# A graph layer kernel: one operand of VectorE's wide products read from PSUM in place of SBUF

## The chip, the cores and the metric

The kernel runs on one core of one Trainium2 chip. Engines: TensorE (PE; its weight loads are PEld), VectorE (DVE), ScalarE (ACT), GpSimd (POOL), SyncE (SP). The metric is the device time of one launch in microseconds (us).

## The reference, cut to what matters

Two layers of a graph network over 6250 nodes with 256 features and E = 206250 edges, sorted by target node `dst`:

```
# layer 0: a table of x @ W[r] for all 16 relations, gathered by edge, summed by node
proj = einsum('ni,rio->rno', feat, W)
m    = (proj[etypes, src_idx] + bias) * norm_per_edge
out  = segment_sum(m, dst_idx)            # once forward (Wf), once backward (Wb)
x    = layernorm(x + 2*(x @ loop) + self_bias + forward + backward)
# layer 1: attention over the incoming edges
z      = x @ W.T
logits = z[src] @ a_src + z[dst] @ a_dst + e_feat @ a_e
e      = leaky_relu(logits, 0.2)
ex     = exp(e - segment_max(e, dst)[dst])
h_out  = segment_sum(ex / segment_sum(ex, dst)[dst] * z[src], dst)
x      = layernorm(x + h_out)
```

## The kernel before

The nodes are padded to 49 tiles of 128. Each layer is a gather of table rows by edge, followed by a product with a 0/1 matrix on TensorE, which sums the 128 gathered rows into the 128 nodes of a tile.

Stages, each a block of its own, in order of time:

1. **Preparation** (to about 770 us). TensorE projects `table_f` (x times all `Wf`) while VectorE counts and ranks the edges.
2. **Forward gather** (`ahead_of`, about 770 to 3130 us). GpSimd gathers rows of `table_f`, 128 rows to an indirect DMA (L1014), two of them to a group. A ring of six buffers (`RING`) holds six groups. For each group ScalarE copies the row numbers to `index` (L970), VectorE makes the 0/1 matrix `match` (L1063), TensorE multiplies it with the gathered rows (L1196), and VectorE adds the sums to `acc_f` (L1074). 18 groups make a lap. Beside that TensorE projects `table_b`, one tile of 8 blocks in a lap (L1215); ScalarE copies each block from PSUM (L977); SP stores it. In the first 25 laps VectorE also sorts the edges by their source: three groups make a batch, and for each batch it makes `off_hot` and `blk_hot` (L1099, L1100, a comparison of the steps 0 to 127 in `iota_h` with numbers in `drawn`) and two `val_hot` (L1105, `off_hot` times `drawn`), all in fp16. There are 6 batches in a lap and 150 in all. GpSimd writes the sorted runs back (L1023), twice in a lap.
3. **Backward gather** (`behind`, about 3137 to 5400 us). The same with `table_b` (L1409, L1376, L1450, L1551, L1461). In the first 33 laps VectorE also forms the products of the edge features with the vector `a_edge`: 25 edges a partition at a time (125 x 1600 elements), a multiplication (L1485) and a reduction (L1489), twice in a lap and 66 times in all.
4. **Attention** (`four`, about 5540 to 7900 us). GpSimd gathers rows of `z_table` (L1811), four gathers to a group and six groups to a turn. VectorE, TensorE and ScalarE work on older groups, each step a fixed number of groups behind (`staggered`). ScalarE's `add_dst` adds the target's term to the transposed edge terms in `ps_v` and writes `raw` (L1840); VectorE's `new_max` turns `raw` into `logit` with the leaky step, max(0.2 raw, raw) (L1886), and takes its maximum (L1889). Then come `prob`, its transposition, and the sums (L1845, L1938, L1851, L1949, L1912).
5. **Layer norm** of the result.

Each engine runs its own program in the order written; engines wait for each other on semaphores. No scheduler reorders anything. GpSimd's gather of a group waits for `staged` (the row numbers), which ScalarE writes when the buffer of the ring is free (`summed`).

The lines that the steps below touch most:

```
L1090  steps:  iota_h[0:EDGE_ROWS, 0:wide] ... .to_broadcast([EDGE_ROWS, SUB, wide // 2, 2])
L1099  dve.tensor_tensor(off_hot[q], steps(RUN), values(bank, 1, k, RUN), ALU.is_equal)
L1100  dve.tensor_tensor(blk_hot[q], steps(P),   values(bank, 0, k, P),   ALU.is_equal)
L1485  dve.tensor_tensor(feat[half], feat[half], a_edge.unsqueeze(1).to_broadcast(...), ALU.mult)
L1840  act.activation(raw, ps_v, ACT.Identity, bias=s_dst)
L1886  dve.scalar_tensor_tensor(logit, raw, ALPHA, raw, ALU.mult, ALU.max)
```

Of the kernel before, what the change touches and what calls it, by code (L numbers as in the profile page):

```python
# [26 lines left out]
P = 128  # L27
# [6 lines left out]
ALU = mybir.AluOpType  # L34
ACT = mybir.ActivationFunctionType
AX = mybir.AxisListType

EDGE_ROWS = 125
# [13 lines left out]
BANKS = 4  # L52
STRIP = LAP * RING
SUM_BANKS = 3
PROJ_BANKS = 3
ROW = 260
COUNT = 256
DENOM = 257
# [19 lines left out]
def gnn(nc, x_pad, xT_pad, src, dst, edge_attr, edge_type, Wf, Wb, loop_weight, forward_bias,  # L78
# [54 lines left out]
    with ExitStack() as whole:  # L133
# [726 lines left out]
        with ExitStack() as two:  # L860
# [19 lines left out]
            with ExitStack() as ahead_of:  # L880
# [16 lines left out]
                ps_sum = psum("ps_sum_f", [P, SUM_BANKS, 512], ahead_of)  # L897
                ps_table = psum("ps_table", [P, PROJ_BANKS, 512], ahead_of)
                ps_sort = psum("ps_sort", [P, 2, 512], ahead_of)
                drawn_made = sem("drawn_made")  # L900
                off_made = sem("off_made")
                hot_made = sem("hot_made")
# [145 lines left out]
                def _(dve):  # L1048
# [3 lines left out]
                    for q in range(RING):  # L1052
                        dve.sem_inc(added[q], 1)
                    dve.sem_inc(hot_used, 2)
                    dve.wait_ge(cleared, 2)
                    dve.wait_ge(slots_landed, 16)

                    def match_group(turn, q):
# [28 lines left out]
                        return drawn[:, bank, field, k * SUB:(k + 1) * SUB, :].unsqueeze(2).to_broadcast([EDGE_ROWS, SUB, wide // 2, 2])  # L1087

                    def steps(wide):
                        return iota_h[0:EDGE_ROWS, 0:wide].rearrange("p (v w) -> p v w", w=2).unsqueeze(1)\  # L1090
                            .to_broadcast([EDGE_ROWS, SUB, wide // 2, 2])

                    def by_two(tile):
# [179 lines left out]
            with ExitStack() as behind:  # L1273
# [16 lines left out]
                shares = sem("shares")  # L1290
                prepared = sem("prepared")
                ps_turn = psum("ps_turn", [P, GC, 512], behind)
                feat_all = sb("feat_b", [P, 2, PIECE, ED], scope=behind)
                feat = feat_all[0:EDGE_ROWS, :, :, :]
                feature = sb("feature", [EDGE_ROWS, EC], scope=behind)
# [104 lines left out]

                @block.gpsimd
                def _(pool):
                    pool.wait_ge(cleared, 3)

                    def gather(turn, q):
                        pool.wait_ge(staged[q], turn + (turn0 + 1))
                        pool.nop(nofuse=True)
                        for u in range(GROUP_M):
                            pool.indirect_dma_start(  # L1409
                                gathered[:, q, u, 0:D], None, rows_of_b,  # L1410
                                bass.IndirectOffsetOnAxis(ap=index[:, q, u:u + 1], axis=0)).then_inc(landed[q], 16)

                    def one_lap(lap, late=False):
                        for m in range(STRIP):
                            gather(lap * LAP + m // RING, m % RING)
                            if isinstance(lap, int) and lap == FEAT_LAPS + 2 and m < GC:
                                if m == 0:
                                    pool.wait_ge(plain_stored, 16)
                                pool.indirect_dma_start(
                                    rows_a[:, m, :], None, plain.ap(),  # L1420
                                    bass.IndirectOffsetOnAxis(ap=at_a[:, m:m + 1], axis=0)).then_inc(a_rows_landed, 16)

                    def rest():
                        for m in range(2 * RING):
                            gather(LAPS * LAP + m // RING, m % RING)

                    laps(pool, one_lap, rest)
                    for q in range(RING):
                        pool.wait_ge(landed[q], LANDED_BEFORE[2])

                @block.vector
                def _(dve):
# [6 lines left out]
                    dve.wait_ge(shares, 3)  # L1439
                    dve.wait_ge(loop_landed, 16 * (KC + 2))  # L1440
                    dve.wait_ge(a_landed, 16)
                    dve.wait_ge(cleared, 4)
                    dve.wait_ge(slots_landed, 32)

                    def match_group(turn, q):
# [36 lines left out]
                    def dot(lap, half, part):  # L1482
                        if part == 0:
                            dve.wait_ge(feat_loaded[half], lap * 16 + 16)
                            dve.tensor_tensor(feat[:, half, :, :], feat[:, half, :, :],  # L1485
                                              a_edge[:, :].unsqueeze(1).to_broadcast([EDGE_ROWS, PIECE, ED]), ALU.mult).then_inc(multiplied, 1)
                        else:
                            dve.wait_ge(multiplied, lap * 2 + (half + 1))
                            dve.tensor_reduce(feature[:, bass.ds(lap * 2 * PIECE + half * PIECE, PIECE)], feat[:, half, :, :],  # L1489
                                              AX.X, ALU.add).then_inc(reduced, 1)  # L1490
# [256 lines left out]
            with ExitStack() as four:  # L1747
# [8 lines left out]
                probT = s4("probT", [P, 2, SIZE])  # L1756
                v_edge = s4("v_edge", [P, RING, GROUP])
                s_dst = s4("s_dst", [P, RING])
                top = s4("top", [P, RING])
                neg_max = s4("neg_max", [P, RING])  # L1760
                drop = s4("drop", [P, RING])
# [55 lines left out]
                @block.scalar  # L1817
                def _(act):
                    for q in range(RING):
                        act.sem_inc(probT_made[q], 1)  # L1820

                    def stage(turn, q):

                        act.wait_ge(summed[q], turn + (turn0 + 1))
                        there = bass.ds(turn * (RING * GROUP) + q * GROUP, GROUP)
                        act.activation(index[:, q, :], slots_sb_a[:, there, 1], ACT.Copy).then_inc(staged[q], 1)
                        at = act.value_load(owner_sb_a[0:1, bass.ds(turn * RING + q, 1)], min_val=0, max_val=(NT - 1) * ROW)
                        act.activation(s_dst[:, q:q + 1], acc_b[:, bass.ds(at + S_DST, 1)], ACT.Copy)

                    def add_v(turn, q):  # L1830

                        act.wait_ge(v_made, turn * RING + (q + 1))
                        for u in range(GROUP):
                            last = act.activation(spread_e[:, q, u, :], spread_e[:, q, u, :], ACT.Identity,  # L1834
                                                  bias=v_edge[:, q, u:u + 1])
                        last.then_inc(spread_made, 1)

                    def add_dst(turn, q):
                        act.wait_ge(v_turned, turn * RING + (q + 1))
                        act.activation(raw[:, q % 2, :], ps_v[:, q % 2, :], ACT.Identity,  # L1840
                                       bias=s_dst[:, q:q + 1]).then_inc(raw_made, 1)

                    def to_prob(turn, q):
                        act.wait_ge(maxed[q], turn + 1)
                        act.activation(prob[:, q % 2, :, :].rearrange("p u e -> p (u e)"), logit[:, q % 2, :], ACT.Exp,  # L1845
                                       bias=neg_max[:, q:q + 1])
                        act.activation(shrink[:, q:q + 1], drop[:, q:q + 1], ACT.Exp).then_inc(prob_made, 1)  # L1847

                    def copy_probT(turn, q):
                        act.wait_ge(prob_turned, turn * RING + (q + 1))  # L1850
                        act.activation(probT[:, q % 2, :], ps_p[:, q % 2, :], ACT.Copy).then_inc(probT_made[q], 1)  # L1851

                    staggered(act, [(add_v, 4), (to_prob, 5), (add_dst, 4), (stage, 0), (copy_probT, 5)])

                @block.vector
                def _(dve):
# [24 lines left out]
                    def new_max(turn, q):  # L1881
                        at = kept[q] = owner_of(turn, q)
                        old = acc_b[:, bass.ds(at + NEG_MAX, 1)]

                        dve.wait_ge(raw_made, turn * RING + (q + 1))
                        dve.scalar_tensor_tensor(logit[:, q % 2, :], raw[:, q % 2, :], ALPHA, raw[:, q % 2, :],  # L1886
                                                 ALU.mult, ALU.max).then_inc(logit_made[q], 1)
                        dve.wait_ge(logit_made[q], turn + 1)
                        dve.tensor_reduce(top[:, q:q + 1], logit[:, q % 2, :], AX.X, ALU.max).then_inc(top_made, 1)  # L1889
                        dve.wait_ge(top_made, turn * RING + (q + 1))  # L1890

                        if q:
                            dve.wait_ge(maxed[q - 1], turn + 1)
                        elif not isinstance(turn, int) or turn:
                            dve.wait_ge(maxed[RING - 1], turn)
                        dve.scalar_tensor_tensor(neg_max[:, q:q + 1], top[:, q:q + 1], -1.0, old, ALU.mult, ALU.min)\
                            .then_inc(lowered, 1)
                        dve.wait_ge(lowered, turn * RING + (q + 1))
                        dve.tensor_tensor(drop[:, q:q + 1], neg_max[:, q:q + 1], old, ALU.subtract).then_inc(dropped, 1)
                        dve.wait_ge(dropped, turn * RING + (q + 1))  # L1900
                        dve.tensor_scalar(old, neg_max[:, q:q + 1], 1.0, None, ALU.mult).then_inc(maxed[q], 1)  # L1901
# [146 lines left out]
```

## Time and profile before

| | us |
|---|---|
| median of 3 runs | 8034.91 (8033.56 to 8052.65) |
| the profiled execution, its own time | 8022.86 |
| its span, first to last instruction | 8021.0 |
| POOL busy in the span | 5278.3 (66%) |
| PE busy | 5533.4 (69%) |
| DVE busy | 4303.5 (54%) |
| ACT busy | 2428.8 (30%) |

Busy time is counted over the whole span, and the stages have different limits, so the shares say little by themselves. What sets the time of a stage is read from that stage: which engine runs through it without a wait for another one.

### The profile page before, as it was taken

How to read it: one execution, taken by the hardware profiler on the slowest of the kernel's cores; microseconds unless marked ns; L12 is line 12 of the kernel's file. 1: busy time of each engine (PE TensorE's matmuls, PEld its weight loads, DVE VectorE, ACT ScalarE, POOL GpSimd, SP SyncE). 2: the span in 40 equal slices, each digit the busy share in tenths (PEclk: the TensorE clock that was granted, in tenths of full speed). 3: DMA queues.
4: the chain of work that ended last, by engine and by line, in shares of the span. 5: the costliest groups of instructions: out<-in, count | busy, mean ns of one | idle time of the engine just before them, and what ended most of it. 6: DMA issues, size and time to landing. Idle time of an engine off the chain costs nothing. (4 is left out here: it accounts for less than half of the span.)

```text
span 8021.0 us, 108378 instructions
## 1 busy us (share of the span) xinstructions
PE 5533.4 (69%) x19514; PEld 3543.0 (44%) x19514; DVE 4303.5 (54%) x12358; ACT 2428.8 (30%) x7359; POOL 5278.3 (66%) x5387
## 2 busy tenths in 40 slices
PE   7998877777777776566665667765666666666663
PEld 3443544444444443333333344434555555555552
DVE  8861555555433333454445444336666666666666
ACT  2332111111111111000000000005666666666663
POOL 0001777777777775777777777754777777777771
PEclk9999999999999997666667666667999999999986
DMA  4444444444444547555555543352333333333344
GB/s 156 156 185 158 144 134 138 138 140 139 145 155 155 154 156 130 143 140 143 139 143 142 143 127 110 111 86 68 104 103 105 103 104 103 103 103 104 104 99 62
DMA packets 431683, 1017.16 MB, mean 127 GB/s; under 512 B 161112, under 2 KB 227032, under 8 KB 406405
## 3 DMA queue, kind: packets, MB, share of 16 engines
q0 software_dynamic: 255552, 698.40, 33.9%
q1 hardware_dynamic: 119266, 187.63, 6.8%
q10 hardware_dynamic: 56800, 130.45, 4.5%
q8 instruction: 18, 0.29, 0.0%
q14 instruction: 47, 0.39, 0.0%
HBM read 791.00 MB, written 225.08 MB: 127 GB/s over the span
## 5 line engine op out<-in xcount | busy, mean ns | idle before, releaser
L1014 POOL DMA_INDIRECT gathered_f<-table_f,index x1716 | 1701.8, 992 | 726.3 <-issue 473.1
L1811 POOL DMA_INDIRECT gathered_z<-z_table,index x1824 | 1770.8, 971 | 587.5 <-issue 472.0
L1409 POOL DMA_INDIRECT gathered_b<-table_b,index x1716 | 1697.8, 989 | 578.2 <-issue 475.9
L1551 PE MATMUL ps_sum_b<-gathered_b,match_b 128*128 128x257 f32 x3432 | 1362.8, 547 | 848.6 <-DMA gathered_b<-table_b,index 711.1
L1551 PEld LDWEIGHTS ps_sum_b<-gathered_b,match_b 128*128 128x128 f32 x3432 | 847.4, 268 | 1350.9 <-DMA gathered_b<-table_b,index 824.8
L1196 PE MATMUL ps_sum_f<-gathered_f,match_f 128*128 128x257 f32 x3432 | 995.0, 420 | 596.3 <-DMA gathered_f<-table_f,index 551.0
L1949 PE MATMUL ps_o<-gathered_z,probT 128*128 128x258 f32 x3648 | 1057.1, 441 | 378.4 <-ACT probT L1851 378.4
L1196 PEld LDWEIGHTS ps_sum_f<-gathered_f,match_f 128*128 128x128 f32 x3432 | 645.6, 202 | 1003.3 <-DMA gathered_f<-table_f,index 599.6
L1074 DVE TENSOR_TENSOR acc_f<-acc_f,ps_sum_f 128x257 f32 x858 | 363.7, 424 | 1232.3 <-PE ps_sum_f L1196 1205.0
L1461 DVE TENSOR_TENSOR acc_b<-acc_b,ps_sum_b 128x257 f32 x858 | 363.4, 424 | 1217.4 <-PE ps_sum_b L1551 1194.1
L1949 PEld LDWEIGHTS ps_o<-gathered_z,probT 128*128 128x128 f32 x3648 | 743.8, 214 | 587.3 <-issue 325.3
L1376 ACT ACTIVATE index<-slots_sb_b 128x2 uint32 (+1 forms) x858 | 174.0, 203 | 2069.2 <-PE ps_sum_b L1551 2062.2
L1215 PE MATMUL ps_table<-acc_b,xT 128*128 128x512 f32 x1568 | 786.0, 627 | 18.6 <-DMA xT<-in_xT_pad_dram 18.6
L751 PE MATMUL ps_proj<-acc_b,xT 128*128 128x512 f32 x1568 | 681.7, 598 | 58.2 <-DMA xT<-in_xT_pad_dram 50.1
L1938 PE MATMUL ps_p<-ident,prob 128*128 128x128 f32 x1824 | 302.5, 290 | 413.8 <-ACT shrink L1847 413.2
L970 ACT ACTIVATE index<-slots_sb_f 128x2 uint32 (+1 forms) x858 | 173.9, 203 | 1347.0 <-PE ps_sum_f L1196 1325.0
L1834 ACT ACTIVATE spread_e<-spread_e,v_edge 128x128 f32<-128x128 f32 x1824 | 576.9, 390 | 7.9 <-DVE v_edge L1879 7.9
L1845 ACT ACTIVATE prob<-logit,neg_max 128x512 f32<-128x512 f32 x456 | 329.1, 722 | 781.5 <-DVE acc_b L1901 781.5
L751 PEld LDWEIGHTS ps_proj<-acc_b,xT 128*128 128x128 f32 x1568 | 301.1, 192 | 437.1 <-issue 367.7
L1886 DVE SCALAR_TENSOR_TENSOR logit<-raw 128x512 f32<-128x512 f32 x456 | 325.7, 714 | 290.3 <-issue 286.3
L1215 PEld LDWEIGHTS ps_table<-acc_b,xT 128*128 128x128 f32 x1568 | 321.3, 205 | 256.0 <-issue 210.4
L1450 DVE TENSOR_SCALAR match_b<-iota,slots_sb_b 128x128 f32<-128x128 f32 x1716 | 427.6, 302 | 7.7 <-issue 7.5
(260 smaller groups left out, 5917.5 us busy)
## 6 DMA issues: line engine op xcount, KB each, us to landing
table_f<-acc_b ACTq DMA_DIRECT2D x98, 1024.0 KB, 4.2
table_b<-acc_b SPq DMA_DIRECT2D x98, 1024.0 KB, 4.7
feat_b<-in_edge_attr_dram SPq DMA_DIRECT2D x66, 781.2 KB
gathered_z<-z_table,index POOLq DMA_INDIRECT x1824, 2.8
gathered_f<-table_f,index POOLq DMA_INDIRECT x1716, 2.8
gathered_b<-table_b,index POOLq DMA_INDIRECT x1716, 2.9
slots_sb_a<-sorted_f SPq DMA_DIRECT2D x456, 8.0 KB
z_table<-z_row SPq DMA_DIRECT2D x49, 129.0 KB, 2.2
```

Source lines behind the costliest of these rows:

```text
L751: last = nc.tensor.matmul(ps_proj[:, g % BANKS, :], xT[:, buf, k, :], w_rel[:, k, r0:r0 + 512 // D, :], start=(k == 0), stop=(k == KC - 1))
L1014: pool.indirect_dma_start(gathered[:, q, u, 0:D], None, rows_of_f, bass.IndirectOffsetOnAxis(ap=index[:, q, u:u + 1], axis=0)).then_inc(la ...
L1074: dve.tensor_tensor(acc_f[:, bass.ds(at, COUNT + 1)], acc_f[:, bass.ds(at, COUNT + 1)], ps_sum[:, q % SUM_BANKS, 0:COUNT + 1], ALU.add).th ...
L1196: last = nc.tensor.matmul(ps_sum[:, q % SUM_BANKS, 0:COUNT + 1], match[:, q, u, :], gathered[:, q, u, 0:COUNT + 1], start=(u == 0), stop=( ...
L1215: last = nc.tensor.matmul(ps_table[:, g % PROJ_BANKS, :], xT[:, 0, k, :], w_rel[:, k, r0:r0 + 512 // D, :], start=(k == 0), stop=(k == KC ...
L1409: pool.indirect_dma_start(gathered[:, q, u, 0:D], None, rows_of_b, bass.IndirectOffsetOnAxis(ap=index[:, q, u:u + 1], axis=0)).then_inc(la ...
L1450: last = dve.tensor_scalar(match[:, q, u, :], iota[:, :], slots_sb_b[:, there, 1], None, ALU.is_equal)
L1461: dve.tensor_tensor(acc_b[:, bass.ds(at, COUNT + 1)], acc_b[:, bass.ds(at, COUNT + 1)], ps_sum[:, q % SUM_BANKS, 0:COUNT + 1], ALU.add).th ...
L1551: last = nc.tensor.matmul(ps_sum[:, q % SUM_BANKS, 0:COUNT + 1], match[:, q, u, :], gathered[:, q, u, 0:COUNT + 1], start=(u == 0), stop=( ...
L1811: pool.indirect_dma_start(gathered[:, q, u, 0:DENOM + 1], None, z_table.ap(), bass.IndirectOffsetOnAxis(ap=index[:, q, u:u + 1], axis=0)). ...
L1834: last = act.activation(spread_e[:, q, u, :], spread_e[:, q, u, :], ACT.Identity, bias=v_edge[:, q, u:u + 1])
L1949: last = nc.tensor.matmul(ps_o[:, q % (RING // 2), 0:DENOM + 1], probT[:, q % 2, u * P:(u + 1) * P], gathered[:, q, u, 0:DENOM + 1], start ...
```

## The change

Three instructions of VectorE that read two tensors from SBUF read one of them from PSUM instead.

- **Steps.** A new PSUM bank `ps_steps` gets a copy of `iota` (fp32) at the start of the forward gather. `off_hot` and `blk_hot` compare with it in place of `iota_h` (fp16, SBUF). `val_hot` is left as it is, with both inputs in SBUF. PSUM has eight banks; to have one free, the projection of `table_b` goes over two banks of `ps_table` in place of three (`PROJ_BANKS`), so block g waits for ScalarE's copy of block g - 2 in place of g - 3.
- **Feature products.** `a_edge` is copied once into a part of `ps_turn`, a PSUM tensor that isn't used before the products are done, and the multiplication reads it there.
- **Leaky step.** The logit is max(v + s, 0.2 v + 0.2 s). ScalarE now writes the second term into `raw` (scale 0.2, bias `s_low`), and VectorE takes v from `ps_v`, adds `s_dst` and takes the maximum with `raw`. ScalarE makes `s_low` (0.2 times the target's term) with one more small instruction for each group.

The counts of `cleared` rise by the two copies.

```diff
-PROJ_BANKS = 3
+PROJ_BANKS = 2
...
+                ps_steps = psum("ps_steps", [P, 512], ahead_of)[:, 0:P]
...
-                    dve.wait_ge(cleared, 2)
+                    dve.tensor_copy(ps_steps, iota[:, :]).then_inc(cleared, 1)
+                    dve.wait_ge(cleared, 3)
...
                     def steps(wide):
-                        return iota_h[0:EDGE_ROWS, 0:wide].rearrange("p (v w) -> p v w", w=2).unsqueeze(1)\
+                        return ps_steps[0:EDGE_ROWS, 0:wide].rearrange("p (v w) -> p v w", w=2).unsqueeze(1)\
                             .to_broadcast([EDGE_ROWS, SUB, wide // 2, 2])
...
+                ps_edge = ps_turn[0:EDGE_ROWS, 0, 0:ED]
...
-                    dve.wait_ge(cleared, 4)
+                    dve.tensor_copy(ps_edge, a_edge[:, :]).then_inc(cleared, 1)
+                    dve.wait_ge(cleared, 6)
...
                             dve.tensor_tensor(feat[:, half, :, :], feat[:, half, :, :],
-                                              a_edge[:, :].unsqueeze(1).to_broadcast([EDGE_ROWS, PIECE, ED]), ALU.mult).then_inc(multiplied, 1)
+                                              ps_edge.unsqueeze(1).to_broadcast([EDGE_ROWS, PIECE, ED]), ALU.mult).then_inc(multiplied, 1)
...
                         act.activation(s_dst[:, q:q + 1], acc_b[:, bass.ds(at + S_DST, 1)], ACT.Copy)
+                        act.activation(s_low[:, q:q + 1], acc_b[:, bass.ds(at + S_DST, 1)], ACT.Copy, scale=ALPHA)
...
                         act.activation(raw[:, q % 2, :], ps_v[:, q % 2, :], ACT.Identity,
-                                       bias=s_dst[:, q:q + 1]).then_inc(raw_made, 1)
+                                       bias=s_low[:, q:q + 1], scale=ALPHA).then_inc(raw_made, 1)
...
-                        dve.scalar_tensor_tensor(logit[:, q % 2, :], raw[:, q % 2, :], ALPHA, raw[:, q % 2, :],
-                                                 ALU.mult, ALU.max).then_inc(logit_made[q], 1)
+                        dve.scalar_tensor_tensor(logit[:, q % 2, :], ps_v[:, q % 2, :], s_dst[:, q:q + 1], raw[:, q % 2, :],
+                                                 ALU.add, ALU.max).then_inc(logit_made[q], 1)
```

No instruction changes its place. ScalarE's stream in the attention stage, one group, before (`raw` is `add_dst`, `index` and `s_dst` are the staging of a later group, `probT` the copy of the turned probabilities):

```order
L1840 ACTIVATE raw<-ps_v,s_dst 128x512
L1826 ISA
L1826 ACTIVATE index<-slots_sb_a 128x4
L1827 ISA
L1827 TENSOR_LOAD owner_sb_a
L1827 ISA x2
L1828 ISA
L1828 ACTIVATE s_dst<-acc_b 128x1
L1851 ACTIVATE probT<-ps_p 128x512
```

The same group in the changed kernel:

```order
L1846 ACTIVATE raw<-ps_v,s_low 128x512
L1831 ISA
L1831 ACTIVATE index<-slots_sb_a 128x4
L1832 ISA
L1832 TENSOR_LOAD owner_sb_a
L1832 ISA x2
L1833 ISA
L1833 ACTIVATE s_dst<-acc_b 128x1
L1834 ACTIVATE s_low<-acc_b 128x1
L1857 ACTIVATE probT<-ps_p 128x512
```

One instruction, `s_low`, stands behind `index` and ahead of `probT`.

## Rows read from the trace of the kernel before

**Rows 1.** Groups of instructions: the gathers. Columns: count | busy us, mean ns | idle before.

```profile
L1811 POOL DMA_INDIRECT gathered_z<-z_table,index x1824 | 1770.8, 971 | 587.5 <-issue 472.0 <-ACT index L1826 115.5
L1014 POOL DMA_INDIRECT gathered_f<-table_f,index x1716 | 1701.8, 992 | 726.3 <-issue 473.1 <-ACT index L970 253.2
L1409 POOL DMA_INDIRECT gathered_b<-table_b,index x1716 | 1697.8, 989 | 578.2 <-issue 475.9 <-ACT index L1376 102.3
```

**Rows 2.** Waits of POOL: total us, times, longest us.

```profile
POOL gathered_f L1014 <- ACT index L970: 253.2, 165, 182.9
```

**Rows 3.** Busy time of L1014 in two stretches: 21 laps that sort, 17 later ones.

```profile
871.00:1938.00 1067.00, 777.25 (x757) 0.96 0.44 138
2281.00:3050.00 769.00, 579.60 (x613) 0.92 0.52 152
```

**Rows 4.** Timeline, forward gather, at a `blk_hot`: start us, duration us, engine, line.

```profile
1291.89 0.88 DVE L1100 TENSOR_TENSOR blk_hot<-iota_h,drawn 125x1408 f16<-125x1408 f16 x1
1291.99 1.60 POOL L1014 DMA_INDIRECT gathered_f<-table_f,index  x1 [0.30 <-issue]
```

**Rows 5.** Timeline, forward gather, at the two `val_hot` of a batch.

```profile
1303.20 0.95 DVE L1105 TENSOR_TENSOR val_hot<-off_hot,drawn 125x704 f16<-125x704 f16 x2
1303.29 1.25 POOL L1014 DMA_INDIRECT gathered_f<-table_f,index  x1 [0.30 <-ACT index L970]
```

**Rows 6.** Timeline, backward gather: a product of the features, then a reduction.

```profile
3159.08 1.82 DVE L1485 TENSOR_TENSOR feat_b<-feat_b,a_edge_b 125x1600 f32<-125x1600 f32 x1
3160.16 1.56 POOL L1409 DMA_INDIRECT gathered_b<-table_b,index  x1 [0.30 <-ACT index L1376]
...
3163.04 1.82 DVE L1489 TENSOR_REDUCE feature<-feat_b 125x25 f32<-125x1600 f32 x1
3163.27 0.95 POOL L1409 DMA_INDIRECT gathered_b<-table_b,index  x1 [0.30 <-issue]
```

**Rows 7.** Timeline, attention, at a leaky step.

```profile
5560.94 0.69 DVE L1886 SCALAR_TENSOR_TENSOR logit<-raw 128x512 f32<-128x512 f32 x1 [0.50 <-issue]
5561.15 1.31 POOL L1811 DMA_INDIRECT gathered_z<-z_table,index  x1 [0.30 <-issue]
```

**Rows 8.** Timeline, attention, at an addition that reads one tensor from PSUM.

```profile
6001.88 0.48 DVE L1912 SCALAR_TENSOR_TENSOR acc_b<-acc_b,shrink,ps_o 128x258 f32 x1
6002.04 0.95 POOL L1811 DMA_INDIRECT gathered_z<-z_table,index  x1 [0.30 <-issue]
```

**Rows 9.** Groups of instructions: durations on the other lines of the sum.

```profile
L1023 POOL DMA_INDIRECT runs<-merged,run_now x50 | 56.1, 1122 | 15.2 <-issue 14.6 <-ACT index L970 0.6
L1099 DVE TENSOR_TENSOR off_hot<-iota_h,drawn 125x704 f16<-125x704 f16 x150 | 78.7, 525 | 6.7
L1100 DVE TENSOR_TENSOR blk_hot<-iota_h,drawn 125x1408 f16<-125x1408 f16 x150 | 133.0, 886 | 0.0
L1105 DVE TENSOR_TENSOR val_hot<-off_hot,drawn 125x704 f16<-125x704 f16 x300 | 143.5, 520 | 0.0
L1485 DVE TENSOR_TENSOR feat_b<-feat_b,a_edge_b 125x1600 f32<-125x1600 f32 x66 | 120.3, 1823 | 0.0
L1886 DVE SCALAR_TENSOR_TENSOR logit<-raw 128x512 f32<-128x512 f32 x456 | 325.7, 714 | 290.3 <-issue 286.3 <-ACT raw L1840 4.0
L1912 DVE SCALAR_TENSOR_TENSOR acc_b<-acc_b,shrink,ps_o 128x258 f32 x456 | 220.5, 483 | 152.1 <-PE ps_o L1949 95.5 <-issue 45.8
L1074 DVE TENSOR_TENSOR acc_f<-acc_f,ps_sum_f 128x257 f32 x858 | 363.7, 424 | 1232.3 <-PE ps_sum_f L1196 1205.0 <-issue 25.3
L1828 ACT ACTIVATE s_dst<-acc_b 128x1 f32 x456 | 87.8, 193 | 9.5 <-issue 2.2
L977 ACT ACTIVATE acc_b<-ps_table 128x512 f32<-128x512 f32 x392 | 234.1, 597 | 627.8 <-PE ps_table L1215 627.8
```

**Rows 10.** Busy us of PE, PEld, DVE, ACT, POOL: 21 laps that sort; attention.

```profile
871.00:1938.00 1067.00, 803.30 (x3572) 495.32 (x3571) 611.59 (x1806) 177.22 (x546) 823.93 (x799) 0.96 0.44 138
5697.00:7653.00 1956.00, 1296.57 (x6144) 995.33 (x6144) 1282.56 (x4225) 1284.62 (x3840) 1488.04 (x1537) 0.93 0.39 104
```

More of the change, by code:

```diff
@@ L1402, in _ @@
                 def _(pool):
-                    pool.wait_ge(cleared, 3)
+                    pool.wait_ge(cleared, 4)
                     def gather(turn, q):
@@ L1758, in gnn @@
                 s_dst = s4("s_dst", [P, RING])
+                s_low = s4("s_low", [P, RING])
                 top = s4("top", [P, RING])
```

## The prediction

> **What bounds the kernel now.** I read the groups of gathers first, then where GpSimd (POOL) waits, then the timelines around long gathers. In the three gather stages POOL holds the pace. Its 5256 gathers take 5170 us, and nearly all idle time ahead of them is "issue", about 0.30 us for each instruction [rows 1]: time in which it waits for nobody. What is put down to ScalarE's `index` is 253.2 us in the forward gather, of which 182.9 is one wait at the start of that stage [rows 1, 2]. So a gather costs what it takes plus 0.30 us, and a microsecond off POOL is a microsecond off the kernel, until another engine is late.
>
> How long should a gather take? In the later laps of the forward gather 613 take 579.60 us, 0.9455 us each; in the laps that sort, 757 take 777.25 us, 1.027 each [rows 3]. The work of a gather is the same in both, so something holds it while VectorE sorts. Over whole stages the surplus above 0.9455 is 1701.8 - 1622.5 = 79.3 us forward, 1697.8 - 1622.5 = 75.3 backward, 1770.8 - 1724.6 = 46.2 in attention [rows 1], 201 us in all.
>
> The timelines show what holds it. A gather that starts just after `blk_hot` takes 1.60 us and ends 0.82 after `blk_hot` does (1293.59 against 1292.77) [rows 4]. One that starts 1.08 into a feature product takes 1.56 and ends 0.82 after it [rows 6]. One that starts 0.21 into the leaky step takes 1.31 and ends 0.83 after it [rows 7]. One that starts 0.09 into the first of two `val_hot` takes 1.25 [rows 5]: the two rows are shown as one, and 0.52 [rows 9] after 1303.20 the first ends, 0.82 ahead of the gather's end. Each of these instructions reads two tensors from SBUF. Length isn't the cause: a gather that starts 0.23 into a 1.82 us reduction, which reads one tensor, takes 0.95 [rows 6]. Nor is it the kind of instruction: L1912 reads one tensor from SBUF, one from PSUM and a scalar from SBUF, and a gather that starts 0.16 into it takes 0.95 [rows 8]. So a gather that starts while VectorE reads two SBUF tensors waits for the end of that instruction and then needs some 0.82 us more.
>
> Laid beside VectorE's rows by this pattern (end of the gather 0.82 after the end of the instruction), the held gathers sort into:
> - 66 at feature products, 69.5 us over 0.946 (of the 75.3);
> - 90 at leaky steps, 42.0 us (of the 46.2);
> - 100 at `off_hot` and `blk_hot`, 48.4 us, and 97 at `val_hot`, 23.9 us (together 72.3 of the 79.3);
> - 21 of the 50 run writes, which average 1.122 us [rows 9], at `off_hot` and `blk_hot`, 6.7 us.
>
> **The change part by part.**
>
> *Feature products.* `a_edge` comes from PSUM, so one SBUF input is left, in the form of L1074, a tensor_tensor of one SBUF and one PSUM tensor. Gain 69.5 us. The duration stays near 1.82: L1074 takes 424 ns for 257 elements, and from there to 1823 for 1600 [rows 9] the step is 1.04 ns an element, with or without PSUM.
>
> *Leaky step.* Inputs become `ps_v`, a scalar and `raw`, the mix of L1912. Gain 42.0 us. Its price: L1912 takes 483 ns for 258 elements, and 254 more at 1.04 make about 748, against 714 now [rows 9], so 456 x 0.034 = 16 us more of VectorE. ScalarE gets 456 `s_low` like `s_dst`, 193 ns each [rows 9], 88 us. I cost both at nothing: in 1956 us of attention VectorE is busy 1283 and ScalarE 1285, POOL 1488 and for the rest issuing [rows 10]. `s_low` stands behind `index` on ScalarE, so it doesn't delay the staging of its own group; `probT`, queued behind it, comes 0.19 later, and TensorE's sums with it. The ring holds the groups in between. Without that cover the two would cost 16 + 88 = 104 us.
>
> *Sorting.* `off_hot` and `blk_hot` keep one SBUF input, `drawn`. Gain 48.4 + 6.7 = 55.1 us, with bounds 0 and that, and I take the whole, since the pattern is that of the other two. But here VectorE pays. At 704 elements fp16 takes 525 ns and at 1408 it takes 886, 0.51 ns an element [rows 9]; no row shows fp16 compared with fp32 in PSUM. It lies between no change and the fp32 rate of L1074, which gives 424 + 447 x 1.04 = 0.89 us for `off_hot` and 424 + 1151 x 1.04 = 1.62 for `blk_hot`. I take the upper end, as L1074 is the nearest row with PSUM and fp32: 0.365 + 0.734 = 1.10 us for a batch, 165 us for 150.
>
> The Trainium skill speaks against the change here: its page VectorE: DVE Perf Modes, section The perf-mode tier table, has `tensor_tensor` at twice the rate for 16-bit operands in SBUF and at the plain rate for any operand in PSUM. By it the 165 us are paid; by the other end of the bounds nothing is.
>
> Are the 165 us hidden? In 21 laps that sort VectorE is busy 611.59 of 1067 us [rows 10], and 21 x 6 x 1.10 = 139 make it 750 of some 1010, about 74%. A batch, three groups, is 611.59 / 126 = 4.85 us of VectorE now and 5.95 then, against six gathers of 0.95 + 0.30, 7.5 us. The steps aren't even: the addition (0.42 [rows 9]), `off_hot` and `blk_hot` come in one group, 0.42 + 0.89 + 1.62 = 2.9 us against 2.5, and the next group's `match` is queued behind them on VectorE, with TensorE waiting for it. So that `match` can be late by up to 1 us, and the two lighter groups behind it catch up. POOL runs groups ahead by the ring of six, and TensorE waits for the gathered rows, so a late microsecond there doesn't reach POOL. I cost it at nothing; uncovered it is up to 165 us.
>
> *`val_hot`* isn't changed. Its 23.9 us may move, since gathers and VectorE meet at new offsets. A pair holds one gather by some 0.3 us at most ([rows 5]: 1.25 against 0.95), so the 150 pairs cost between 0 and 45 us. I leave it at 23.9.
>
> *Two banks.* Block g waits for the copy of block g - 2. Blocks come at every second group, 5 us apart, and a copy takes 0.597 us and itself waits for TensorE (627.8 us idle) [rows 9]. Nothing; without that cover 392 x 0.6 = 234 us. The two copies into PSUM at the stage starts, 128 and 64 elements, are below the 0.42 of L1074 each: under 1 us, I take 0.6.
>
> *Sum.* 69.5 + 42.0 + 55.1 - 0.6 = 166 us. The profiled execution took 8022.86, so 7857; the median of the runs shown is 12 us above it, 8034.9, so **7869 us**.
>
> **The rivals.**
>
> *VectorE's longer steps eat the sorting's gain.* If late `match` or late additions do reach POOL in the laps that sort, these laps stay as long as they are: 7869 + 55 = 7924. For: the group with `blk_hot` outlasts a pair of gathers. Against: a quarter of idle time is left.
>
> *Attention becomes bound by its chain.* If the later `probT` and the longer leaky step delay the ring by as much as POOL gains, 7869 + 42 = 7911. For: 115.5 us there are waits for `index`. Against: spread over 274 waits that is 0.42, hardly more than the 0.30 of "issue".
>
> *Not what it says: the hold stays with one SBUF input*, when the operands stand the other way round (PSUM first, SBUF second), which only `off_hot`, `blk_hot` and the leaky step have. Then the longer `blk_hot` holds 121 gathers for up to 0.73 us more each: 8035 - 69.5 + 88 = 8054, slower if the feature product too is held (8123). It decides as soon as one gather that starts inside a PSUM-fed `blk_hot` takes over 1.6 us. Against: L1912. The Trainium skill, page SBUF — State Buffer, section Who interferes with whom, sees contention with GpSimd only for two SBUF inputs or the two-port modes, whichever way round; by it the hold is gone.
>
> *Slower: VectorE becomes the bound of the sorting laps.* Were its additional 165 us fully exposed, 8035 + 165 - 111.5 = 8088. This decides from the point at which its work in a lap passes the lap; it stands at 74% by the sum above.
>
> **How the numbers follow.** Forecast 0.85; sorting's gain eaten 0.06; attention's chain 0.04; hold stays 0.03; VectorE the bound 0.02. About 0.3%, 24 us, is what a measurement here can tell from no change. Faster 0.95, same 0.01, slower 0.04. The forecast's own range is 7845 (no hold at `val_hot`) to 7890 (45 us there); with 5 us for the spread of runs below, and up to the two cheap rivals above, 7840 to 7925.
>
> **What would show it.** Right: gathers of the backward stage and of attention average 0.946 us, those of the sorting laps about 0.97, with the surplus only at `val_hot`; `blk_hot` at 1.62 and `off_hot` at 0.89; POOL's waits for `index` unchanged. Wrong: gathers of 1.3 us and more inside `blk_hot`, the products or the leaky step (the hold stays); waits of POOL for `index` that grow in the sorting laps or in attention (VectorE or ScalarE late); a wait of TensorE for the copies of L977 (two banks).

## The result, and the profile after

| | before | after |
|---|---|---|
| median, us | 8043.78 (4 runs, 8033.56 to 8057.72) | 7838.57 (4 runs, 7836.62 to 7842.65) |
| profiled execution, us | 8022.86 | 7842.65 |
| span, us | 8021.0 | 7840.8 |
| POOL busy, us | 5278.3 | 5106.2 |
| DVE busy, us | 4303.5 | 4472.8 |
| ACT busy, us | 2428.8 | 2441.2 |

The ratio is 0.9744 with a 95% interval of [0.9726, 0.9763]: faster by 2.6%. The forecast was 7869 us with a range of 7840 to 7925, so the direction and the mechanism held and the median came out 1.4 us below the range. Between the two profiled executions the gain is 180.2 us; between the medians it is 205.

The gathers of the changed kernel, as groups of instructions (count | busy us, mean ns | idle before), answer to [rows 1]:

```profile
L1816 POOL DMA_INDIRECT gathered_z<-z_table,index x1824 | 1728.7, 948 | 587.2 <-issue 463.0 <-ACT index L1831 124.2
L1015 POOL DMA_INDIRECT gathered_f<-table_f,index x1716 | 1644.2, 958 | 725.1 <-issue 476.9 <-ACT index L971 248.2
L1412 POOL DMA_INDIRECT gathered_b<-table_b,index x1716 | 1632.0, 951 | 573.6 <-issue 471.7 <-ACT index L1379 101.9
```

The same number of gathers takes 42.1, 57.6 and 65.8 us less. The idle time ahead of them hardly moved (587.5 to 587.2, 726.3 to 725.1, 578.2 to 573.6), so POOL waits no longer than before, and what it saves is saved in the span.

The groups of the instructions that were changed, and of the run writes, against [rows 9]:

```profile
L1892 DVE SCALAR_TENSOR_TENSOR logit<-ps_v,s_dst,raw 128x512 f32<-128x512 f32 x456 | 342.4, 751 | 285.0 <-issue 282.9 <-ACT raw L1846 2.1
...
L1102 DVE TENSOR_TENSOR blk_hot<-ps_steps,drawn 125x1408 f16<-125x1408 f32 x150 | 242.1, 1614 | 0.0
...
L978 ACT ACTIVATE acc_b<-ps_table 128x512 f32<-128x512 f32 x392 | 234.0, 597 | 624.8 <-PE ps_table L1217 624.8
...
L1107 DVE TENSOR_TENSOR val_hot<-off_hot,drawn 125x704 f16<-125x704 f16 x300 | 143.1, 518 | 0.0
...
L1101 DVE TENSOR_TENSOR off_hot<-ps_steps,drawn 125x704 f16<-125x704 f32 x150 | 133.0, 886 | 6.7
...
L1489 DVE TENSOR_TENSOR feat_b<-feat_b,ps_turn 125x1600 f32<-125x1600 f32 x66 | 119.7, 1814 | 0.0
...
L1834 ACT ACTIVATE s_low<-acc_b 128x1 f32 x456 | 85.9, 188 | 0.0
...
L1024 POOL DMA_INDIRECT runs<-merged,run_now x50 | 49.5, 989 | 15.2 <-issue 15.2
```

`blk_hot` went from 886 to 1614 ns and `off_hot` from 525 to 886 (forecast 1.62 and 0.89), the leaky step from 714 to 751 (forecast 748), the feature product stayed. So VectorE is busy 169 us longer, and POOL 172 us less.

Four pairs of rows answer to [rows 4 to 7] (start us, duration us, engine, line). They stand at a `blk_hot` of the changed kernel, at a `val_hot` pair, at a feature product and at a leaky step:

```profile
1289.34 1.61 DVE L1102 TENSOR_TENSOR blk_hot<-ps_steps,drawn 125x1408 f16<-125x1408 f32 x1
1289.51 0.95 POOL L1015 DMA_INDIRECT gathered_f<-table_f,index  x1 [0.30 <-issue]
...
1299.21 0.95 DVE L1107 TENSOR_TENSOR val_hot<-off_hot,drawn 125x704 f16<-125x704 f16 x2
1299.72 1.26 POOL L1015 DMA_INDIRECT gathered_f<-table_f,index  x1 [0.30 <-issue]
...
3091.66 1.81 DVE L1489 TENSOR_TENSOR feat_b<-feat_b,ps_turn 125x1600 f32<-125x1600 f32 x1
3091.88 0.94 POOL L1412 DMA_INDIRECT gathered_b<-table_b,index  x1 [0.31 <-issue]
...
5900.56 0.75 DVE L1892 SCALAR_TENSOR_TENSOR logit<-ps_v,s_dst,raw 128x512 f32<-128x512 f32 x1 [0.65 <-issue]
5900.63 0.95 POOL L1816 DMA_INDIRECT gathered_z<-z_table,index  x1 [0.30 <-issue]
```

A gather that starts 0.17 into the longer `blk_hot`, 0.22 into the product or 0.07 into the leaky step now takes 0.95 us. `val_hot`, which still reads two SBUF tensors, still holds one (1.26). Both operand orders are among these: `blk_hot` has PSUM first, the product PSUM second. The other rows of the two traces say the same. In the kernel before, 201 gathers start 0.06 us or more into `off_hot`, `blk_hot`, a product or a leaky step and 0.15 us or more ahead of its end, and every one takes over 0.98 us. In the changed kernel 349 start so, and the longest takes 0.97.

The busy time of PE, PEld, DVE, ACT and POOL in the same 21 laps that sort, against the first line of [rows 10]:

```profile
861.00:1873.00 1012.00, 794.83 (x3565) 498.82 (x3564) 739.25 (x1799) 176.77 (x545) 769.25 (x797) 0.95 0.47 145
```

The laps take 1012 us in place of 1067, and VectorE is busy 739 of them, 73% (forecast 74%).

### The profile page after: what moved, and what is told of

It is laid out like the page before. It is cut to its first block and busy times, and to the rows that moved or that the text cites. A ratio compares the mean times of both kernels' runs of the same rounds, so it can differ in the third digit from the quotient of the medians.

```text
span 7840.8 us, 108835 instructions
## 1 busy us (share of the span) xinstructions
PE 5485.2 (70%) x19514; PEld 3530.4 (45%) x19514; DVE 4472.8 (57%) x12360; ACT 2441.2 (31%) x7815; POOL 5106.2 (65%) x5387
## 5 line engine op out<-in xcount | busy, mean ns | idle before, releaser
L1015 POOL DMA_INDIRECT gathered_f<-table_f,index x1716 | 1644.2, 958 | 725.1 <-issue 476.9
L1816 POOL DMA_INDIRECT gathered_z<-z_table,index x1824 | 1728.7, 948 | 587.2 <-issue 463.0
L1412 POOL DMA_INDIRECT gathered_b<-table_b,index x1716 | 1632.0, 951 | 573.6 <-issue 471.7
L1555 PE MATMUL ps_sum_b<-gathered_b,match_b 128*128 128x257 f32 x3432 | 1328.8, 537 | 808.0 <-DMA gathered_b<-table_b,index 582.4
L1955 PE MATMUL ps_o<-gathered_z,probT 128*128 128x258 f32 x3648 | 1040.9, 435 | 388.3 <-ACT probT L1857 388.3
L1892 DVE SCALAR_TENSOR_TENSOR logit<-ps_v,s_dst,raw 128x512 f32<-128x512 f32 x456 | 342.4, 751 | 285.0 <-issue 282.9
```

The lines of the kernel that those rows point to most:

```text
L1015: pool.indirect_dma_start(gathered[:, q, u, 0:D], None, rows_of_f, bass.IndirectOffsetOnAxis(ap=index[:, q, u:u + 1], axis=0)).then_inc(la ...
L1412: pool.indirect_dma_start(gathered[:, q, u, 0:D], None, rows_of_b, bass.IndirectOffsetOnAxis(ap=index[:, q, u:u + 1], axis=0)).then_inc(la ...
L1555: last = nc.tensor.matmul(ps_sum[:, q % SUM_BANKS, 0:COUNT + 1], match[:, q, u, :], gathered[:, q, u, 0:COUNT + 1], start=(u == 0), stop=( ...
L1816: pool.indirect_dma_start(gathered[:, q, u, 0:DENOM + 1], None, z_table.ap(), bass.IndirectOffsetOnAxis(ap=index[:, q, u:u + 1], axis=0)). ...
L1955: last = nc.tensor.matmul(ps_o[:, q % (RING // 2), 0:DENOM + 1], probT[:, q % 2, u * P:(u + 1) * P], gathered[:, q, u, 0:DENOM + 1], start ...
```

## The experiments

The theory: POOL sets the pace of the three gather stages, and a gather that starts while VectorE reads two tensors from SBUF is held until that instruction ends. Each experiment is told with the length of a stage from its first gather to its last, and with the *surplus* of its gathers (and of the run writes) over 0.946 us each, both taken from the rows of its trace.

### One edit alone, three times

The kernel before with the steps alone from PSUM (and the two banks that this needs):

```diff
-PROJ_BANKS = 3
+PROJ_BANKS = 2
...
-                        return iota_h[0:EDGE_ROWS, 0:wide].rearrange("p (v w) -> p v w", w=2).unsqueeze(1)\
+                        return ps_steps[0:EDGE_ROWS, 0:wide].rearrange("p (v w) -> p v w", w=2).unsqueeze(1)\
```

> The kernel before with the first edit alone: steps from PSUM, table_b projected over two banks. Theory (gathers are held by instructions that read two SBUF tensors, and POOL sets the pace): the forward gather stage gets shorter by the 55 us that off_hot and blk_hot cost POOL, plus 0 to 20 from val_hot, which meets the gathers at new offsets; time 0.68 to 0.93% below the kernel before; the two other gather stages as before. Rival (VectorE's 165 us come through): less than 30 us, and POOL waits for index in the sorting laps.

Measured: ratio 0.9917 [0.9901, 0.9934]. The forward stage took 2261.0 us against 2325.2 in the first profile of the kernel before; `val_hot` cost 10.4 us in place of 23.9.

The feature product alone:

```diff
-                                              a_edge[:, :].unsqueeze(1).to_broadcast([EDGE_ROWS, PIECE, ED]), ALU.mult).then_inc(multiplied, 1)
+                                              ps_edge.unsqueeze(1).to_broadcast([EDGE_ROWS, PIECE, ED]), ALU.mult).then_inc(multiplied, 1)
```

> The kernel before with the second edit alone: a_edge read from PSUM. Theory: the backward gather stage gets shorter by 66 to 70 us and its gathers average 0.951 us, nothing else moves; time 0.82 to 0.88% below the kernel before. Rival (a long VectorE instruction holds the gathers whatever it reads): no change, gathers at 0.989.

Measured: ratio 0.9912 [0.9895, 0.9928]. The backward stage took 2173.5 us against 2240.8, 67.3 less.

The leaky step alone:

```diff
-                                       bias=s_dst[:, q:q + 1]).then_inc(raw_made, 1)
+                                       bias=s_low[:, q:q + 1], scale=ALPHA).then_inc(raw_made, 1)
...
-                        dve.scalar_tensor_tensor(logit[:, q % 2, :], raw[:, q % 2, :], ALPHA, raw[:, q % 2, :],
-                                                 ALU.mult, ALU.max).then_inc(logit_made[q], 1)
+                        dve.scalar_tensor_tensor(logit[:, q % 2, :], ps_v[:, q % 2, :], s_dst[:, q:q + 1], raw[:, q % 2, :],
+                                                 ALU.add, ALU.max).then_inc(logit_made[q], 1)
```

> The kernel before with the third edit alone: the leaky step from ps_v, with s_low. Theory: the attention stage gets shorter by 42 us, every turn of 24 gathers at 30.0 to 30.1 us; time 0.5 to 0.55% below the kernel before. Rival (the chain of ScalarE and VectorE gets late): under 20 us, with POOL waiting for index in attention longer than 115 us in all.

Measured: ratio 0.993 [0.9913, 0.9946]. The attention stage took 2304.7 us, 42.5 less than in the first profile of the kernel before, but the whole kernel gained 0.70%, 56 us, and the edge of the interval (0.54%) only just meets what was expected. That was the first sign that 42 us is not what the leaky step usually costs. The gathers of the three, as groups:

```profile
L1813 POOL DMA_INDIRECT gathered_z<-z_table,index x1824 | 1803.8, 989 | 584.4 <-issue 481.9 <-ACT index L1828 102.5
...
L1015 POOL DMA_INDIRECT gathered_f<-table_f,index x1716 | 1644.3, 958 | 725.4 <-issue 475.8 <-ACT index L971 249.7
```

These two lines, attention and forward, are of the kernel with the steps alone. Its forward gathers average 958 ns, as in the changed kernel. Its attention, which the edit doesn't touch, took 1803.8 us of gathers, where [rows 1] has 1770.8. The expectation that the two other stages stay as before was missed there; the section on the executions of the kernel before tells why. The kernels with the feature product alone and the leaky step alone:

```profile
L1410 POOL DMA_INDIRECT gathered_b<-table_b,index x1716 | 1632.8, 951 | 573.6 <-issue 475.7 <-ACT index L1377 97.9
```

```profile
L1812 POOL DMA_INDIRECT gathered_z<-z_table,index x1824 | 1728.4, 948 | 586.8 <-issue 464.1 <-ACT index L1827 122.7
```

Each edit takes the holds of its own stage and no others. 0.83 + 0.88 + 0.70 makes 2.4%, against 2.6% for all three; with intervals of about 0.17 each way the difference says nothing.

### What was costed at nothing

```diff
-PROJ_BANKS = 3
+PROJ_BANKS = 2
...
+                    dve.tensor_copy(ps_steps, iota[:, :]).then_inc(cleared, 1)
...
+                        act.activation(s_low[:, q:q + 1], acc_b[:, bass.ds(at + S_DST, 1)], ACT.Copy, scale=ALPHA)
```

> The kernel before with only what was costed at nothing: two banks for the projection of table_b, the copy of iota into PSUM (read by nobody) and ScalarE's s_low (read by nobody). Theory: within 0.1% of the kernel before. Rival (one of the covers isn't there): 88 us slower from s_low, or up to 234 us slower from the copies of the blocks.

Measured: ratio 0.9999 [0.9989, 1.0008] over 10 runs against 13. The two banks, the copy of the steps and `s_low` are free within about 0.1%, 8 us.

### Two SBUF inputs or the doubled fp16 rate

The change does two things at once to `blk_hot`: one input leaves SBUF, and the instruction loses the doubled rate of fp16 (0.51 ns an element in [rows 9]). Reading the steps from the fp32 `iota` in SBUF loses the rate and keeps both inputs there:

```diff
-                        return iota_h[0:EDGE_ROWS, 0:wide].rearrange("p (v w) -> p v w", w=2).unsqueeze(1)\
+                        return iota[0:EDGE_ROWS, 0:wide].rearrange("p (v w) -> p v w", w=2).unsqueeze(1)\
```

> The kernel before with the steps of off_hot and blk_hot read from the fp32 iota in SBUF in place of the fp16 one: two SBUF inputs at the rate that the PSUM form has. Theory (two SBUF inputs hold a gather until the instruction ends): blk_hot near 1.62 us holds a gather for 0.87 on average in place of 0.37, so the forward gather stage is 50 to 110 us longer than in the kernel before, with gathers of up to 2.4 us. Rival (the doubled rate of fp16 is what holds the gathers): the stage is 55 us shorter, as with PSUM. Rival (VectorE's own length costs as much as the holds): the gathers stay at 0.946 and POOL waits for index.

Measured: ratio 1.01 [1.0085, 1.0116], about 1% longer. The forward stage took 2401.9 us, 76.7 more than in [rows 1]'s profile. At `blk_hot` 124 gathers are held, by 0.57 us on average and not the 0.87 expected, where 82 were held by 0.53 before. Its groups, and the timeline at the longest gather:

```profile
L1014 POOL DMA_INDIRECT gathered_f<-table_f,index x1716 | 1761.7, 1027 | 724.4 <-issue 469.2 <-ACT index L970 255.2
...
L1100 DVE TENSOR_TENSOR blk_hot<-iota,drawn 125x1408 f16<-125x1408 f32 x150 | 243.0, 1620 | 0.0
L1099 DVE TENSOR_TENSOR off_hot<-iota,drawn 125x704 f16<-125x704 f32 x150 | 133.7, 892 | 6.7
L1023 POOL DMA_INDIRECT runs<-merged,run_now x50 | 73.4, 1468 | 15.2 <-issue 12.2 <-ACT index L970 3.0
```

```profile
1505.64 1.62 DVE L1100 TENSOR_TENSOR blk_hot<-iota,drawn 125x1408 f16<-125x1408 f32 x1
1505.67 2.40 POOL L1014 DMA_INDIRECT gathered_f<-table_f,index  x1 [0.30 <-issue]
```

The durations on VectorE are those of the changed kernel (1620 and 892 ns against 1614 and 886); only where the steps lie differs. From SBUF the gather takes 2.40 us and ends 0.81 after `blk_hot` (1508.07 against 1507.26); from PSUM it takes 0.95. So neither the length nor the rate holds the gathers: the second SBUF input does. POOL's waits for `index` (255.2 us, 253.2 before) show that VectorE's extra time itself costs 2 us at most here.

### The last instruction with two SBUF inputs

`val_hot` multiplies `off_hot` with `drawn`. With `drawn` in PSUM instead of the steps, all four wide instructions of a batch keep one SBUF input:

```diff
-                drawn = sf("drawn", [EDGE_ROWS, 2, 4, CW, 2], F16)
...
-                ps_steps = psum("ps_steps", [P, 512], ahead_of)[:, 0:P]
+                ps_drawn = psum("ps_drawn", [P, 512], ahead_of)[0:EDGE_ROWS, 0:8 * CW].rearrange("p (b f c) -> p b f c", b=2, f=4)
...
+                        dve.tensor_scalar(ps_drawn[:, bank, :, :], fields[0:EDGE_ROWS, :, bass.ds(s * CW, CW)],
+                                          1.0, None, ALU.mult).then_inc(drawn_made, 1)
...
+                        return ps_drawn[:, bank, field, k * SUB:(k + 1) * SUB].unsqueeze(2).to_broadcast([EDGE_ROWS, SUB, wide])
```

> The changed kernel with drawn in a PSUM bank, as fp32 and without its pairs of copies, in place of the steps: off_hot, blk_hot and the two val_hot all keep one SBUF input. Theory: the 13 us that val_hot still costs in the changed kernel go, sorting laps at 47.6 us; val_hot goes from 0.52 to 0.89, so VectorE has 300 x 0.37 = 111 us more, hidden; 10 to 14 us below the changed kernel. Rival (VectorE at about 85% in the sorting laps is too late for the ring): slower than the changed kernel, with POOL waiting for index there.

Measured: 7835.99 us (5 runs, 7833.55 to 7837.68), ratio to the kernel before 0.9735 [0.9721, 0.9748]. No gather is held at `val_hot` any more, and the laps that sort take 47.7 to 48.0 us. The same 21 laps:

```profile
860.00:1862.00 1002.00, 791.94 (x3575) 501.51 (x3576) 826.50 (x1812) 177.52 (x548) 759.19 (x797) 0.96 0.47 147
```

VectorE is busy 826.5 of 1002 us, 82%, and POOL still doesn't wait for it. The forward stage took 2249.9 us, 11.4 less than in the changed kernel, but the median is only 2.6 below that kernel's, in another series, where 10 to 14 was expected. So both were timed side by side:

> The changed kernel with drawn in PSUM in place of the steps, timed next to the changed kernel. Theory: 9 to 12 us faster than it, all of it in the forward gather stage (2250 against 2261 us). Rival: what the forward stage gains is given back in the next hand-over, so the two times agree within 3 us.

Measured: `drawn` in PSUM 7840.76 us (7837.73 to 7842.14), ratio 0.9748 [0.9734, 0.9761]; the changed kernel beside it 7849.26 (7837.65 to 7855.28), ratio 0.976 [0.9747, 0.9774]. In the profiles the forward stage is 2250.4 against 2257.4 us, 7 less and not 9, while the backward and attention stages happened to be 5.4 and 5.1 longer, so the profiled spans stand the other way round. The holds at `val_hot` are gone; that the whole kernel is faster by it lies within what these runs can't tell apart.

### Why the executions of the kernel before differ

> The kernel before, unchanged, profiled a second time. The prediction moved its sum by the 12 us between the first profiled execution and the median. Theory A (the executions of the kernel before differ by how often the gathers happen to be held): the time less the surplus of the gathers over 0.946 us is the same as in the first profile, 8021.0 - 207 = 7814, within 4 us, and a longer execution has a larger surplus. Theory B (they differ by something else, that the changed kernel has too): the surplus is 207 again whatever the span is.

> The kernel before, unchanged, a third profile. Two profiles of it differ by 17.6 us in span, with 90 and 132 gathers held at the leaky step (45.3 and 68.5 us of surplus in attention). Theory: the attention stage less its surplus is 2299 to 2302 us again, and where the surplus lies above 45 us the attention stage is longer than the 2347.2 of the first profile by as much; forward 2235 to 2238 and backward 2164 to 2166 less their surplus. Rival: attention less surplus varies by 10 us and more, so that something besides the holds differs between executions.

> The kernel before, unchanged, a fourth profile: as for the third, with another draw of the holds at the leaky step (the forward and backward stages within 5 us of the other profiles).

Here is every profile of the kernel before, and those of the changed one (us):

| profile | span | gathers held at the leaky step, us of it | surplus in all | span less surplus |
|---|---|---|---|---|
| before, the one that the prediction read | 8021.0 | 90, 42.0 | 206.9 | 7814.1 |
| before, second | 8038.6 | 132, 61.6 | 237.0 | 7801.6 |
| before, third | 8048.0 | 132, 61.9 | 245.2 | 7802.8 |
| before, fourth | 8052.2 | 132, 62.2 | 248.0 | 7804.2 |
| changed | 7840.8 | 0 | 34.8 | 7806.0 |
| changed, second | 7835.8 | 0 | 28.8 | 7807.0 |
| changed, third | 7833.9 | 0 | 27.1 | 7806.8 |

The gathers of attention in the second and the fourth profile of the kernel before, against the 1770.8 us of [rows 1]:

```profile
L1811 POOL DMA_INDIRECT gathered_z<-z_table,index x1824 | 1794.0, 984 | 583.4 <-issue 478.3 <-ACT index L1826 105.1
```

```profile
L1811 POOL DMA_INDIRECT gathered_z<-z_table,index x1824 | 1796.2, 985 | 585.0 <-issue 478.3 <-ACT index L1826 106.7
```

The attention stage took 2347.2, 2367.6, 2369.1 and 2370.4 us; less its own surplus that is 2301.9, 2299.1, 2298.7 and 2299.7, where 2299 to 2302 was expected. Theory A's 4 us for the whole span was missed: the second profile is 12 below the first by that measure, so the first was also some 10 us long outside the holds. With that limit the holds account for it: the other six profiles of the table agree on a span less surplus of 7802 to 7807 us, with and without the change. Four other kernels whose leaky step was as before had 127 to 152 gathers held there. The profile that the prediction read had the fewest of all.

How that count can differ shows in where the gathers start. Not every gather that starts inside a leaky step with two SBUF inputs is held. This one, in the first profile, starts 0.02 us into it and takes 0.95:

```profile
6009.53 0.74 DVE L1886 SCALAR_TENSOR_TENSOR logit<-raw 128x512 f32<-128x512 f32 x1 [0.66 <-issue]
6009.55 0.95 POOL L1811 DMA_INDIRECT gathered_z<-z_table,index  x1 [0.30 <-issue]
```

In the eight profiles of kernels with the old leaky step, no gather that starts less than 0.044 us into it takes over 0.96 us, and every one that starts 0.046 to 0.4 us into it takes 1.12 or more. In the first profile 429 gathers start between 0.10 us ahead of a leaky step and 0.15 us ahead of its end; 349 of them start ahead of it or within its first 0.05 us, right at this edge, so a shift of a few hundredths of a microsecond decides over dozens of holds. What shifts them from one execution to the next is open.

The table shows a small price too. Without the change the three later profiles have 7801.6 to 7804.2 us outside the holds, with it the three have 7806.0 to 7807.0, so 2 to 5 us of the gain come back as idle time. About 3 of them lie in attention: less its surplus it takes 2302 us in all six profiles with the new leaky step, and 2299 to 2300 in seven of the eight with the old one (2301.9 in the first). `s_low` alone doesn't do it (2298.6 in the kernel with only what was costed at nothing); whether the longer leaky step does, or POOL, which catches up with ScalarE sooner, is not shown.

The changed kernel again:

> The changed kernel, unchanged, profiled and timed again. Theory: without holds at the leaky step its executions lie close together, within 10 us of each other where those of the kernel before are some 30 apart; surplus of the gathers 33 us, val_hot 13 of it, the rest near 1100 to 1108 us outside the gather stages.

> The changed kernel, unchanged, a third profile. Its executions lie between 7836.6 and 7855.3 us, wider than those with drawn in PSUM (7833.6 to 7842.1). Theory: what still varies is how often val_hot holds a gather, so a span above 7841 us comes with more than the 12.8 us of the first profile at val_hot; the forward stage less all its surplus is 2238 us again. Rival: the span varies with the surplus at val_hot between 10 and 14 us, so something outside these holds does it.

Measured: 7849.26 us (5 runs, 7837.65 to 7855.28), so its executions can be 17.6 us apart, not within 10; a single run later took 7835.69. `val_hot` cost 12.8, 10.9 and 10.3 us in the three profiles, and the forward stage less its surplus was 2238 us again in the third. No profile fell on an execution longer than 7842.65 us, so whether the longer ones have more holds at `val_hot` is not shown.

## Why the prediction came out as it did

- **What bounds the kernel** was right. POOL's busy time fell by 172.1 us and the span by 180.2; the idle time ahead of the gathers stayed (1892.0 us before, 1885.9 after).
- **The hold by two SBUF inputs** was right, in both operand orders, and the fp32 experiment excludes length and rate. The prediction has every gather held that starts inside such an instruction; at the leaky step the first 0.044 us are free of it, and of the 250 gathers that start inside a leaky step in the first profile only 90 are held; 156 of the other 160 start in that first stretch. The Trainium skill's rule (SBUF — State Buffer, Who interferes with whom), that a VectorE instruction with at most one SBUF input, outside the two-port modes, doesn't contend with GpSimd, agrees with the 0.95 us gathers above.
- **VectorE's price** was right: 1614 and 886 ns against 1.62 and 0.89. It cost 3 us at most: VectorE is 73% busy in the laps that sort, and the forward stage less its surplus is 2237 to 2238 us in all profiles with the longer `blk_hot`, and 2236 to 2238 in those with the shorter one. The Trainium skill's rule (VectorE: DVE Perf Modes, The perf-mode tier table), that `tensor_tensor` runs at the plain rate with any operand in PSUM, agrees with the 1614 ns. But the steps in PSUM are fp32 too, and fp32 steps in SBUF took 1620, so these runs don't tell the two causes apart.
- **Feature products and sorting** were right: the 69.5 and 55.1 us are gone, and the run writes average 0.989.
- **Two banks, the copy of the steps and `s_low` at nothing** was right within 0.1% (0.9999). The new leaky step as a whole gives back some 3 us in attention, as told above.
- **`val_hot` "I leave it at 23.9"** missed: 12.8 us, inside the 0 to 45 of its bounds. 75 gathers are held by 0.17 us on average where 97 were held by 0.25.
- **The step that failed** is the last of the sum: "so 7857; the median of the runs shown is 12 us above it, 8034.9, so 7869". It took the distance between the profiled execution and the median for something that the changed kernel keeps. In the profiles it is for the most part the very thing that the change removes: the leaky step's "Gain 42.0 us" was the count of one execution with 90 held gathers, where others have 127 to 152 and 60 to 71 us. The runs behind that median were not profiled, so for them this is inferred. Without the 12 us and with `val_hot` at 12.8 the sum would have been 7846. From there to the 7842.65 of the profiled execution, the changed kernel is 8.1 us shorter outside the holds (7806.0 against the first profile's 7814.1), and its gathers lose 5 us more at instructions that the sum left out; the median of its four runs lies 4.1 below that.
- The rivals fell. POOL's waits for `index` in attention grew from 115.5 to 124.2 us, but its idle time there in all did not (587.5 to 587.2), so the chain took at most the 3 us named above. No gather inside a PSUM-fed instruction is held, and the sorting laps got shorter.

## What to carry to other kernels

Where GpSimd's indirect DMAs set the pace, compare the duration of one in stretches with and without wide VectorE work, and look for VectorE instructions with two SBUF tensors. Moving one operand to PSUM can be worth it even where it nearly doubles the instruction, as long as VectorE has idle time. And where a cost depends on how two engines happen to meet, read it from several executions: the same holds that a change removes can be what separates the profiled execution from the median.

## What had not been expected

In attention the number of held gathers differs between executions of one program (90 against 132, three times, in the kernel before), and with it the length of that stage by 20 us. Most gathers near a leaky step start within a few hundredths of a microsecond of the edge between held and not held; why fewer of them lay beyond it in the first profile is open. The two series of the kernel that has no holds at either `val_hot` or the leaky step ran within 4.1 and 4.4 us, where ten runs of the kernel before spanned 28.6 (8034.99 to 8063.55).
